# Value projections of six head pairs as three products of two-part operands

**Profiler page.** One profiled execution on the slowest core, in us unless ns is written; L12 is line 12 of the kernel. 1 busy time (PEld: TensorE's weight loads), 2 busy tenths in 40 slices (PEclk: granted clock), 3 DMA queues, 4 the chain that ended last, 5 costly groups with the idle time before them and its releaser, 6 DMA issues.

```text
span 1475.5 us, 31683 instructions
## 1 busy us (share of the span) xinstructions
PE 1456.2 (99%) x12905; PEld 1202.7 (82%) x12905; DVE 1378.0 (93%) x1480; ACT 1162.0 (79%) x1199; POOL 208.7 (14%) x153
## 2 busy tenths in 40 slices
PE   9999999999999999999999999999999999999997
PEld 5687787778878888788987799877997889998765
DVE  8999999999999999999999999999999999999877
ACT  5788788877887878878788788887788878887884
POOL 7000320010200101001200012001010001000233
PEclk9999999999999999999999999999999999999998
DMA  1010222211222220122220222221122221032221
GB/s 49 1 7 4 10 15 9 11 6 12 8 8 11 9 14 5 7 11 9 16 8 4 8 9 16 9 10 5 13 9 9 10 9 6 5 60 11 8 9 29
DMA packets 19361, 17.31 MB, mean 12 GB/s; under 512 B 9936, under 2 KB 15568, under 8 KB 19216
## 3 DMA queue, kind: packets, MB, share of 16 engines
q1 hardware_dynamic: 19216, 15.28, 19.8%
HBM read 5.71 MB, written 1.05 MB: 5 GB/s over the span
## 4 chain that ended last, share of the span: by engine, by line
PE 95%; DVE 3%; issue 1%; POOL 1%; ACT 0%; DVEq 0%; ACTq 0%; POOLq 0%
PE ps L883 47%; PE ps L842 32%; PE ps L926 8%; PE ps L1000 6%; DVE chunk_max L646 1%; PE ps L850 1%; DVE chunk_max L788 1%; DVE xn L613 0%; DVE stats L602 0%; POOL rstd L332 0%; POOL var_eps L329 0%; DVE x_sb L730 0%; DVE xn L763 0%; DVE attn L715 0%; PE ps L1106 0%
## 5 line engine op out<-in xcount | busy, mean ns | idle before, releaser
L670 DVE TENSOR_TENSOR probs_lo<-probs,probs_hi 128x1024 fp32r<-128x1024 f32 x512 | 649.4, 1268 | 66.4 <-ACT probs_hi L468 58.8
L461 ACT ACTIVATE probs<-ps 128x1024 f32<-128x1024 f32 x512 | 525.7, 1027 | 232.0 <-PE ps L842 231.1
L646 DVE TENSOR_REDUCE chunk_max<-ps 128x2 f32<-128x1024 f32 x496 | 603.3, 1217 | 1.9 <-PE ps L926 1.8
L468 ACT CAST probs_hi<-probs 128x1024 fp32r<-128x1024 f32 x512 | 537.4, 1050 | 16.3
L842 PE MATMUL ps<-staged 64*128 64x512 f32 x3072 | 468.9, 396 | 0.9 <-ACT probs L461 0.9
L883 PE MATMUL ps<-probs_hi,values_hi 64*65 64x512 f32 x2040 | 448.6, 395 | 0.5 <-ACT numer L566 0.4
L883 PE MATMUL ps<-probs_lo,values_hi 64*65 64x512 f32 x2040 | 444.9, 390 | 0.0
L883 PE MATMUL ps<-probs_hi,values_lo 64*65 64x512 f32 x2040 | 444.0, 389 | 0.0
L842 PEld LDWEIGHTS ps<-staged 64*128 64x128 f32 x3072 | 323.2, 185 | 51.6 <-ACT probs L461 12.0
L926 PE MATMUL ps<-staged 64*128 64x512 f32 x1024 | 224.7, 393 | 3.6 <-DVE chunk_max L646 2.0
L883 PEld LDWEIGHTS ps<-probs_lo,values_hi 64*65 64x65 f32 x2040 | 181.0, 132 | 56.8
(11 more groups left out here) (117 smaller groups left out, 586.4 us busy)
## 6 DMA issues: line engine op xcount, KB each, us to landing
recip<-recip SPq DMA_DIRECT2D x31, 256.0 KB, 11.1
wp<-in_w_pair_dram SPq DMA_DIRECT2D x8, 257.0 KB, 2.7
x_first<-in_x_dram SPq DMA_DIRECT2D x4, 256.0 KB, 3.8
out_dram<-xn SPq DMA_DIRECT2D x4, 256.0 KB, 2.3
ffn<-in_w_ffn_dram SPq DMA_DIRECT2D x1, 832.0 KB, 14.3
wo<-in_w_out_dram SPq DMA_DIRECT2D x8, 64.0 KB, 1.8
max_rows<-minus_max SPq DMA_DIRECT2D x32, 4.0 KB
sums<-numer SPq DMA_DIRECT2D x31, 4.0 KB, 2.0
```

The costliest lines, as they stand in the source:

```text
L461: nc.scalar.activation(probs[:, g % 2, :].rearrange("p (b c) -> p b c", c=CH), ps[:, SC:SC + 2, :], ACT.Exp, scale=SCALE).then_inc(probs_r ...
L468: nc.scalar.copy(probs_hi[:, g % 4, :], probs[:, g % 2, :]).then_inc(hi_ready, 1)
L646: nc.vector.tensor_reduce(chunk_max[:, k % 2, :, t, c], ps[:, a:a + 2, :], AX.X, ALU.max).then_inc(aux_free, 2)
L670: nc.vector.tensor_tensor(probs_lo[:, g % 4, :], probs[:, g % 2, :], probs_hi[:, g % 4, :].bitcast(F32), ALU.subtract).then_inc(lo_ready, 1)
```

**Old kernel.**

- median of 3 runs: 1477.16 us (1476.42 to 1477.48)
- the profiled execution's own time: 1477.3 us
- its span: 1475.5 us
- granted TensorE clock, mean: 0.997
- TensorE matmuls, busy: 1456.2 us (99%)
- TensorE weight loads, busy: 1202.7 us (82%)
- VectorE, busy: 1378.0 us (93%)
- ScalarE, busy: 1162.0 us (79%)
- GpSimd, busy: 208.7 us (14%)

**Task.**

```python
x = x + _layernorm(_L0_attn_ref(_layernorm(x, axis=-1), ...), axis=-1)

def _L0_attn_ref(x, W_w, W_b, out_w, out_b):
    qkv = x @ W_w.T + W_b                       # W_w: (3 * 16 * 64, 128)
    Q, K, V = jnp.split(qkv, 3, axis=-1)
    q, k, v = map(split_heads, (Q, K, V))
    dots = jnp.einsum('bhik,bhjk->bhij', q, k) * scale
    attn = jax.nn.softmax(dots, axis=-1)
    out = jnp.einsum('bhij,bhjk->bhik', attn, v)
    out = out.transpose(0, 2, 1, 3).reshape(b, n, H * DH)
    return out @ out_w.T + out_b
```

**Change tried.** From the third pair on, the value projections also use the two-part operands: for each tile of 128 tokens three products of fp32r operands take the place of one of fp32. w_hi and w_lo are widened from 256 to 384 columns, so that they hold the values' weights as well, and the cast and the subtraction that fill them are widened alike. Pairs 0 and 1 and the output projections stay as they are.

```diff
--- before.py
+++ after.py
@@ -146,7 +146,7 @@
         xnT = sb("xnT", [P, N])
 
         x_hi, x_lo = sb("x_hi", [P, N], F32R), sb("x_lo", [P, N], F32R)
-        w_hi, w_lo = sb("w_hi", [P, 2 * P], F32R), sb("w_lo", [P, 2 * P], F32R)
+        w_hi, w_lo = sb("w_hi", [P, 3 * P], F32R), sb("w_lo", [P, 3 * P], F32R)
         wp = sb("wp", [P, w_pair.shape[2]])
         wo = sb("wo", [P, P])
         vec = sb("vec", [P, vecs.shape[1]])
@@ -362,7 +362,7 @@
 
             def weights_lo(p):
                 pool.wait_ge(w_hi_ready, p - 1)
-                nc.gpsimd.tensor_tensor(w_lo[:, :], wp[:, 0:2 * P], w_hi[:, :].bitcast(F32),
+                nc.gpsimd.tensor_tensor(w_lo[:, :], wp[:, 0:3 * P], w_hi[:, :].bitcast(F32),
                                         ALU.subtract).then_inc(w_lo_ready, 1)
 
             def x1_of(c):
@@ -552,7 +552,7 @@
                     nc.scalar.copy(x_hi[:, cols], xnT[:, cols]).then_inc(x_hi_ready, 1)
                 if p + 2 < PAIRS and r == 28:
                     act.wait_ge(wp_in, 16 * (p + 3))
-                    nc.scalar.copy(w_hi[:, :], wp[:, 0:2 * P]).then_inc(w_hi_ready, 1)
+                    nc.scalar.copy(w_hi[:, :], wp[:, 0:3 * P]).then_inc(w_hi_ready, 1)
                 if p == LAST and r == 25:
 
                     act.wait_ge(scores_ready, 2 * T * (BLOCKS - 1))
@@ -978,25 +978,28 @@
 
                         pe.wait_ge(xnT_ready, 2 if unit == ("keys_queries", 0, 1) else 4)
                 parts = None
-                if kind == "keys_queries" and p >= 2:
+                if kind != "out" and p >= 2:
                     pe.wait_ge(x_lo_ready, 4)
                     pe.wait_ge(w_lo_ready, p - 1)
                     parts = ((w_hi, x_hi), (w_lo, x_hi), (w_hi, x_lo))
-                count = {"keys_queries": 3 if parts else 1, "value": 4, "out": 2}[kind]
+                count = {"keys_queries": 3 if parts else 1, "value": 12 if parts else 4, "out": 2}[kind]
                 for i in range(count):
                     for r in range(2):
                         j = r ^ swap
-                        rows, dst = half[r], ps[:, a + j, i * P:(i + 1) * P]
+                        rows = half[r]
                         if kind == "keys_queries":
                             w = (WK, WQ)[j]
                             weights, norm = parts[i] if parts else (wp, xnT)
                             dst, lhs, rhs = ps[:, a + j, :], weights[rows, w:w + P], norm[rows, c * CH:(c + 1) * CH]
                         elif kind == "value":
-                            t = 8 * c + 4 * j + i
-                            lhs, rhs = xnT[rows, t * P:(t + 1) * P], wp[rows, WV:WV + P]
+
+                            n = i // 3 if parts else i
+                            weights, norm = parts[i % 3] if parts else (wp, xnT)
+                            t, dst = 8 * c + 4 * j + n, ps[:, a + j, n * P:(n + 1) * P]
+                            lhs, rhs = norm[rows, t * P:(t + 1) * P], weights[rows, WV:WV + P]
                         else:
                             t = 4 * c + 2 * j + i
-                            lhs, rhs = heads_out[rows, t * P:(t + 1) * P], wo[rows, :]
+                            dst, lhs, rhs = ps[:, a + j, i * P:(i + 1) * P], heads_out[rows, t * P:(t + 1) * P], wo[rows, :]
                         ins = nc.tensor.matmul(dst, lhs, rhs, start=not swap and i == 0, stop=bool(swap) and i == count - 1)
                         if i == count - 1:
                             ins.then_inc(aux_full if swap else unit_part, 1)
```

**Outcome.** The kernel now needs 0.62% more time.

| | before | after |
|---|---|---|
| median | 1477.07 us (4 runs, 1476.42 to 1477.48) | 1486.12 us (4 runs, 1485.82 to 1486.56) |
| span of the profiled execution | 1475.5 us | 1484.0 us |
| its granted TensorE clock | 0.997 | 0.997 |

The kernel is slower by 9 us: the ratio is 1.0062, with a 95% interval of 1.0048 to 1.0077.

The account below looks back on a forecast made before the run. The prediction took TensorE to bound the kernel: 24 value halves growing by 0.4 us add 10 us, and 1 to 2 us return from shorter VectorE waits. It forecast 1486 us, between 1479.5 and 1493 us.

Parts of the forecast that it names:

- TensorE bounds this stretch and the loss lands in the time: Chain that ended last, 95% TensorE: what a value half gains or loses there lands in the time nearly in full.
- the load would set the slot, and not the columns: New value products: loading 128 weight columns takes an estimated 0.108 us a slot, against 0.06 us for the columns.
- The hope on the other side: Value halves: loads overlap better, columns set the slot at 0.06 us, a half takes 0.7 us, kernel 1474.5 us.
- The feared miss: Value halves: narrow products stream as slowly as fp32, 0.2 us a slot, about 1515 us; one chance in ten.
- The sizes: Value halves of six pairs: each grows from 0.81 to about 1.24 us, by 0.4 us; 24 halves add 10 us.
- The 1 to 2 us that were to return: Waits ahead of the value products: 1 to 2 us come back, as VectorE's late tiles are waited for less.
- twelve products in a new half: Value half after the change: twelve products of one instruction each, in twelve slots, for eight slots before.
- the wider cast and subtraction cost nothing: ScalarE and GpSimd, 384 columns for 256, five or six times: tenths of a microsecond, off the path.

**Why the prediction was right, and by how much its terms were off.**

The main cause of the 9 us (1477.07 to 1486.12 us) is the count of weight loads. An fp32 product is two instructions on TensorE, a product of operands in two parts (a rounded high part and the rest) is three, each with a load of 128 weight columns of its own; a slot, that is a pair of matmuls on the two halves of the rows, takes about 0.11 us in either form. The value projections of a head pair are issued in four bursts, called halves below as each is half a unit. Six head pairs have 24 of them, and each went from 8 slots to 12. With only the third product left out, so that a half had 8 slots of rounded operands, the kernel took 1476.45 us.

- **That TensorE bounds this stretch and the loss lands in the time** held. TensorE has 95% of the chain that ended last, before and after. With the third product left out the kernel was back at the time of before (ratio 0.9988 to 1.0007).
- **That the load would set the slot, and not the columns** was an inference from load durations (185 ns for 128 columns, 132 ns for 65). The runs bear it out. With 65 columns loaded instead of 128 (63 of each 128 tokens left out), at the same moving columns and the same number of instructions, a slot fell from 0.112 to 0.060 us and the kernel to 1472.32 us. With 64 columns moved instead of 128 the slot stayed at 0.11 us and the time at 1486.34 us. The Trainium skill (TensorE: Matmul & The Clock Gate, "LDWEIGHTS (loading the stationary operand)") puts a load at its columns divided by 1.2, in ns, which gives an estimate of 107 ns for 128 columns. The trace agrees nearly with that as the distance from load to load, 0.112 us; the recorded duration of one load is 187 ns.
- **The hope on the other side,** that loads overlap better than their durations tell and the 128 columns set the slot at 0.06 us, giving 1474.5 us, did not come true; but the kernel with short loads shows what such slots would have been worth. At 0.060 us a slot it took 1472.32 us. Over the 24 halves, from the start of each to the start of the third slot behind it, it took 4.2 us less than fp32 (29.3 for 33.5 us), where the 1474.5 us counted on 2.6 us. Left out of that sum was that an fp32 half also holds up what follows: the slot behind it lasts 0.31 us, not 0.23 us.
- **The feared miss,** narrow products of these operands streaming at the fp32 pace and 1515 us, is ruled out by the kernel with short loads: 128 moving columns fit into 0.060 us. With 256 columns moved a slot took 0.120 us and the kernel 1488.96 us, close to the 0.115 us that the rate of the wide products (512 columns in 0.23 us) gives.
- **The sizes.** The slot was put at 0.108 us and measured 0.112 us. A new half was put at 1.24 us and took 1.28 us. The sum also left out the hold-up behind a half: an fp32 half takes 0.81 us but makes the slot behind it 0.08 us longer (0.31 for 0.23 us), and behind a new half none or 0.05 us of this is left. These two misses nearly cancel, which is luck: a half was to grow by 0.4 us, and with the slots behind counted in the 24 halves grew by 9.6 us (33.5 to 43.1 us), 0.40 us each. The 1 to 2 us that were to return, as VectorE's late tiles are waited for less, did: two of the 24 halves no longer waited, and measured from the slot ahead to the start of the half the waits fell by 1.3 us. That makes 8.3 us, for 8.5 us between the two profiled executions and 9.05 us between the medians; the 0.5 us between these two is within the spread of single runs (1476.42 to 1477.48 us before). The prediction also speaks of twelve products in a new half, where by its own count of eight fp32 products for both halves of the rows they are 24 instructions, two to a slot; its twelve slots are right.
- **That the wider cast and subtraction cost nothing** held: with those and the added waits alone, and fp32 products, the kernel took 1477.14 us, against 1476.61 us for the kernel before beside it (ratio 0.9994 to 1.0012).

Why was there nothing to gain from the faster operands? The two instructions of an fp32 product each take about as long as two passes over the columns (a 512-column fp32 instruction lasts 589 ns, a rounded one 387 ns; the 202 ns between them are nearly the 0.23 us of a slot of 512 rounded columns, one more pass). With only 65 columns loaded, the fp32 form still took 0.79 us a half and the kernel 1475.95 us (ratio to before 0.9985 to 1.0004). So per instruction the two passes of fp32 (0.109 us) and the load of 128 columns (0.112 us) cost about the same. Rounded operands halve the passes and leave the load, and three loads replace two. The Trainium skill (FP8 and Floating Point Precision, "TensorE Precision Notes") counts four passes for true fp32; two instructions of two passes each agree with that count.

**What to carry to other kernels.**

Compare forms of a product by slots, each as long as the longer of its weight load and its moving columns. Here a load of 128 columns cost 0.112 us and hid up to nearly 256 columns of rounded operands. So splitting fp32 in three loses at 128 moving columns, and the kernel before shows that it pays at 512. Its projections of keys and queries use fp32 in the first two pairs and the split from the third on. One half of each on the timeline of the matmuls, with the matmul of max_rows, which starts when the half and the three slots behind it are through:

```profile
136.89 1.03 PE L1000 MATMUL ps<-xnT,wp 64*128 64x512 f32 x4
138.44 0.40 PE L842 MATMUL ps<-max_rows,ones 64*128 64x512 f32 x2
```

```profile
1193.86 0.44 PE L1000 MATMUL ps<-x_hi,w_hi 64*128 64x512 f32 x2
...
1195.24 0.46 PE L842 MATMUL ps<-max_rows,ones 64*128 64x512 f32 x2
```

With the three slots behind it the fp32 half takes 1.55 us and the split one 1.38 us. Three slots of 0.23 us taken off, that is 0.86 us for fp32 and 0.69 us for the split.

To gain at narrow widths, change the number or the width of the loads, for instance by letting one loaded operand meet 256 moving columns; that arrangement was timed only for its slot (0.120 us), not built as a working projection.

**What the runs showed of the hardware.**

- The slot of two matmuls on the two halves of the rows, by columns loaded and moved: 128 and 64: 0.11 us; 128 and 128: 0.112 us; 128 and 256: 0.120 us; 65 and 128: 0.060 us; 65 and 512: 0.23 us. All have rounded operands at a granted clock of 0.997 to 0.999.
- Loads of rounded fp32 operands last as long as those of plain fp32 (187 and 187 ns for 128 columns), and follow each other at the same 0.112 us: in this kernel the type speeds up the streaming only.
- A load runs beside the matmul before it even on the same rows: after the change, the first load of a half started at 1189.69 us, 0.23 us ahead of its matmul and together with a 512-column product on both halves of the rows.
- With 65 columns loaded, four instructions issue within 0.060 us, two loads and two matmuls, so at 0.112 us issue was not the limit.
